# Attention scores in float32r, with rounded copies of query and key, and another order on ScalarE

### What is the reference?

```python
qh = q.reshape(B, h, dq, Lq)           # q = layernorm(x); B = 4, h = 8, dq = 64, Lq = 512
kh = k.reshape(B, h, dq, Lk)           # k = v = ctx, Lk = 512
qk = jnp.einsum('bhdq,bhdl->bhql', qh, kh) * scale
sm = jax.nn.softmax(qk, axis=-1)
ret = jnp.einsum('bhql,bhdl->bhdq', sm, vh)
x = x + jnp.tanh(g_xattn[1]) * ret     # after reshaping; gamma is a factor of ret
x = x + jnp.tanh(g_ffn[1]) * L1_ffn(layernorm(x))
```

### What does the change do?

- Query and key are each split into a part rounded to float32r (hi) and the rest (lo), in two buffers each. A score is three float32r matmuls (hi by hi, hi by lo, lo by hi) in place of one in fp32, for each head.
- POOL makes the rounded key and both rests; DVE makes the rounded query from ACT's query.
- ACT computes both exponentials of pair u + 1 ahead of its copy of the transposes of pair u.
- The load of a key tile waits for the split of the tile before in that buffer, not for its scores.

```diff
--- before.py
+++ after.py
@@ -271,6 +271,10 @@
         lowT_lo = sb(first_part, "lowT_lo", [P, P], F32R)
         res = sb(first_part, "res", [P, 2 * D])
         xq = sb(attention, "xq", [P, 2 * D])
+        xq_hi = sb(attention, "xq_hi", [P, 2 * D], F32R)
+        xq_lo = sb(attention, "xq_lo", [P, 2 * D], F32R)
+        k_hi = sb(attention, "k_hi", [P, 2 * D], F32R)
+        k_lo = sb(attention, "k_lo", [P, 2 * D], F32R)
         negm = sb(attention, "negm", [P, RING])
         prob = sb(attention, "prob", [P, RING * S])
         pT = sb(attention, "pT", [P, 2 * RING * S])
@@ -317,6 +321,7 @@
         hT_ones = sem("hT_ones")
         k_raw, v_raw = ([sem(f"{n}{i}") for i in range(2)] for n in ("k_raw", "v_raw"))
         xq_ready, q_stats, q_shift = map(sem, ("xq_ready", "q_stats", "q_shift"))
+        k_split, q_split, xq_hi_done = map(sem, ("k_split", "q_split", "xq_hi_done"))
         s_score, pT_ready, av_ready, inv_psum = (
             [sem(f"{n}{r}") for r in range(2)] for n in ("s_score", "pT_ready", "av_ready", "inv_psum"))
         pT_psum = [sem(f"pT_psum{h}") for h in range(2)]
@@ -472,8 +477,7 @@
             def attend(t):
 
                 n = tile(t.k, t.c + 2)
-                for r in range(2):
-                    sp.wait_ge(s_score[r], KT * (t.i + 1))
+                sp.wait_ge(k_split, 2 * (t.i + 1))
                 keys(n)
                 for r in range(2):
                     sp.wait_ge(av_ready[r], KT * (t.i + 1))
@@ -616,6 +620,25 @@
                 pool.wait_ge(rstd_ready, 2 + NT1 + t + 1)
                 shift_of(t % 2).then_inc(q_shift, 1)
 
+            def split_keys(t):
+
+                raw, hi, lo = (buf(z, t % 2) for z in (kraw, k_hi, k_lo))
+                pool.wait_ge(k_raw[t % 2], 16 * (t // 2 + 1))
+                if t >= 2:
+                    for r in range(2):
+                        pool.wait_ge(s_score[r], KT * (t - 1))
+                pool.tensor_copy(hi, raw).then_inc(k_split, 1)
+                pool.wait_ge(k_split, 2 * t + 1)
+                pool.tensor_tensor(lo, raw, f32(hi), ALU.subtract).then_inc(k_split, 1)
+
+            def split_queries(t):
+
+                pool.wait_ge(xq_hi_done, t + 1)
+                if t >= 2:
+                    for r in range(2):
+                        pool.wait_ge(s_score[r], KT * (t - 1))
+                pool.tensor_tensor(buf(xq_lo, t % 2), buf(xq, t % 2), f32(buf(xq_hi, t % 2)), ALU.subtract).then_inc(q_split, 1)
+
             def add_attention(t):
 
                 pool.wait_ge(av_done, t + 1)
@@ -628,12 +651,17 @@
             second(1)
             query_scale(0)
             query_scale(1)
+            split_keys(0)
+            split_queries(0)
             first(2)
             first(3)
             second(2)
             pool.wait_ge(w_hi_done, 3)
             pool.tensor_tensor(w_lo[:, w_half(1)], wraw[:, w_half(1)], f32(w_hi[:, w_half(1)]), ALU.subtract).then_inc(w_lo_done, 1)
             for t in range(TT):
+                if t + 1 < TT:
+                    split_keys(t + 1)
+                    split_queries(t + 1)
                 if t + 2 < TT:
                     query_scale(t + 2)
                 first(t + 4)
@@ -795,6 +823,7 @@
                 if t.c >= 2:
                     for r in range(2):
                         sc.wait_ge(s_score[r], KT * (t.i - 1))
+                    sc.wait_ge(q_split, t.i - 1)
                 sc.activation(buf(xq, t.b), xtile(t.i), ACT.Identity, scale=rstd[:, t.b:t.b + 1],
                               bias=shift[:, t.b:t.b + 1]).then_inc(xq_ready, 1)
 
@@ -825,12 +854,11 @@
             def step4(k, u):
                 if there(k, u + 1):
                     exponent(k, u + 1, 0)
+                    exponent(k, u + 1, 1)
+                if there(k, u):
+                    probs(k, u)
                 if u % KT == 1 and there(k, u - 2):
                     factors(tile(k, u // KT - 1))
-                if there(k, u):
-                    probs(k, u)
-                if there(k, u + 1):
-                    exponent(k, u + 1, 1)
                 if u % KT == 0 and there(k, u - KT) and there(k, u + KT):
                     query(tile(k, u // KT + 1))
 
@@ -1204,6 +1232,13 @@
                 v.sem_inc(stats_seen, 1)
                 v.bn_aggr(mv[:, 2 * t.b:2 * t.b + 2], st[:, 6 * t.b:6 * t.b + 6]).then_inc(stats_ready, 1)
 
+            def query_hi(t):
+                v.wait_ge(xq_ready, t.i + 1)
+                if t.c >= 2:
+                    for r in range(2):
+                        v.wait_ge(s_score[r], KT * (t.i - 1))
+                v.tensor_copy(buf(xq_hi, t.b), buf(xq, t.b)).then_inc(xq_hi_done, 1)
+
             def score_max(k, u, r):
                 m = 2 * u + r
                 v.wait_ge(s_score[r], 8 * k + (u + 1))
@@ -1244,6 +1279,8 @@
                     probs(k, u)
                 if u % KT == 1 and there(k, u - 2):
                     attention(tile(k, u // KT - 1))
+                if u % KT == 0 and there(k, u - KT) and there(k, u + KT):
+                    query_hi(tile(k, u // KT + 1))
                 if u % KT == 3 and there(k, u):
                     inverse_sums(tile(k, u // KT))
                 if u % KT == 1 and there(k, u) and there(k, u + 8):
@@ -1261,6 +1298,8 @@
             for c in range(2):
                 query_stats(tile(0, c))
                 query_mean(tile(0, c))
+            for c in range(2):
+                query_hi(tile(0, c))
             for u in range(-2, 8):
                 step4(0, u)
             with v.Fori(1, HEADS // 4 - 1) as k:
@@ -1534,11 +1573,14 @@
 
                 t, i = tile(k, u // KT), u % KT
                 if i == 0:
-                    pe.wait_ge(k_raw[t.b], 16 * (t.r + 1))
-                    pe.wait_ge(xq_ready, t.i + 1)
-                for r in range(2):
-                    pe.matmul(score_bank(u, r), xq[head(r), t.b * D + i * P:t.b * D + (i + 1) * P],
-                              kraw[head(r), t.b * D:(t.b + 1) * D], start=True, stop=True).then_inc(s_score[r], 1)
+                    pe.wait_ge(k_split, 2 * (t.i + 1))
+                    pe.wait_ge(q_split, t.i + 1)
+                for n, (q, key) in enumerate(((xq_hi, k_hi), (xq_hi, k_lo), (xq_lo, k_hi))):
+                    for r in range(2):
+                        ins = pe.matmul(score_bank(u, r), q[head(r), t.b * D + i * P:t.b * D + (i + 1) * P],
+                                        key[head(r), t.b * D:(t.b + 1) * D], start=n == 0, stop=n == 2)
+                        if n == 2:
+                            ins.then_inc(s_score[r], 1)
 
             def transposed(k, u):
 
```

### Where does the old version spend its time?

How to read it: one execution, slowest core, us unless ns; L and a number is a source line. 1 busy time by engine, 2 the same in 40 slices (tenths; PEclk the granted TensorE clock), 3 DMA queues, 4 the chain that set the end, 5 groups by cost and what they waited for, 6 DMA issues and landing times.

```text
span 755.0 us, 16658 instructions
## 1 busy us (share of the span) xinstructions
PE 632.1 (84%) x4871; PEld 483.6 (64%) x4872; DVE 504.2 (67%) x975; ACT 421.5 (56%) x886; POOL 337.1 (45%) x396
## 2 busy tenths in 40 slices
PE   2499999938538999999999917888889888778997
PEld 2388888835336878878788703666566666556775
DVE  8545555317875888888888835777777777654653
ACT  4133333313656778787877726767767767643320
POOL 4422222048257677777777436344535351132200
PEclk9999999978857999999999977999999999998999
DMA  6156766449584233233232254534353431000112
GB/s 224 56 163 214 229 214 212 152 79 140 157 310 130 89 107 105 90 112 97 97 110 85 83 122 89 98 76 95 76 103 70 98 69 43 2 1 29 56 57 84
DMA packets 35103, 83.44 MB, mean 111 GB/s; under 512 B 4413, under 2 KB 4413, under 8 KB 34302
## 3 DMA queue, kind: packets, MB, share of 16 engines
q1 hardware_dynamic: 23518, 55.24, 21.6%
q0 software_dynamic: 11552, 27.79, 18.3%
HBM read 59.43 MB, written 23.59 MB: 110 GB/s over the span
## 4 chain that ended last, share of the span: by engine, by line
PE 66%; DVE 10%; issue 8%; POOL 5%; DMA 5%; ACT 5%; ACTq 1%; DVEq 0%; POOLq 0%; SPq 0%
PE bank L1365 38%; PE bank L1571 7%; PE bank L1554 5%; PE bank L1517 4%; PE bank L1356 4%; DMA xs<-y_dram,row 3%; PE bank L1540 3%; POOL xs L544 3%; ACT prob L810 3%; PE bank L1584 2%; POOL id L380 1%; PE bank L1491 1%; DVE hT_lo L1165 1%; DVE st L961 1%; DVE from_e L942 1%
## 5 line engine op out<-in xcount | busy, mean ns | idle before, releaser
L584 POOL TENSOR_TENSOR w_lo<-w,w_hi 128x352 fp32r<-128x352 f32 x117 | 107.3, 946 | 50.3 <-ACT w_hi L747 50.2
L810 ACT ACTIVATE prob<-bank,negm 128x512 f32<-128x512 f32 x128 | 87.8, 686 | 33.2 <-DVE negm L1210 33.1
L544 POOL DMA_INDIRECT xs<-y_dram,row x48 | 75.9, 1581 | 50.8 <-DMA y_dram<-ysb 35.6
L1540 PE MATMUL bank<-kraw,xq 64*128 64x512 f32 x256 | 72.4, 640 | 16.3 <-ACT xq L798 16.3
L1210 DVE TENSOR_REDUCE negm<-bank 128x1 f32<-128x512 f32 x128 | 81.7, 680 | 5.5 <-PE bank L1540 4.6
L747 ACT ACTIVATE w_hi<-w 128x704 fp32r x78 | 61.8, 793 | 34.6 <-PE bank L1365 28.6
L523 POOL TENSOR_SCALAR ve<-mv 128x1 f32<-128x1 f32 x51 | 9.6, 189 | 152.6 <-DVE mv L1205 89.5
L1217 DVE COPY pT<-bank 128x512 f32<-128x512 f32 x64 | 44.0, 688 | 45.8 <-PE bank L1554 45.7
L1554 PEld LDWEIGHTS bank<-ident,prob 64*128 64x128 f32 x1024 | 38.4, 140 | 55.5 <-issue 55.5
L1554 PE MATMUL bank<-ident,prob 64*128 64x64 f32 x1024 | 46.1, 230 | 22.7 <-ACT prob L810 22.7
L1571 PEld LDWEIGHTS bank<-pT,vraw 128*64 128x64 f32 x1024 | 56.1, 137 | 11.4 <-issue 11.4
(11 more groups left out here) (239 smaller groups left out, 1663.7 us busy)
## 6 DMA issues: line engine op xcount, KB each, us to landing
y_dram<-ysb SPq DMA_DIRECT2D x58, 256.0 KB, 2.1
w<-w1T_in SPq DMA_DIRECT2D x8, 704.0 KB, 4.5
craw<-ctxT_in SPq DMA_DIRECT2D x4, 1024.0 KB, 8.1
xs<-x_in SPq DMA_DIRECT2D x8, 512.0 KB, 5.0
xn_dram<-xn SPq DMA_DIRECT2D x4, 1024.0 KB, 5.0
kraw<-ctx_in SPq DMA_DIRECT2D x16, 256.0 KB, 2.6
vraw<-ctxT_in SPq DMA_DIRECT2D x16, 256.0 KB, 2.7
out<-res SPq DMA_DIRECT2D x16, 256.0 KB, 2.0
```

The source lines that it names most:

```text
L544: pool.indirect_dma_start(out=xs[:, t * D:(t + 1) * D], out_offset=None, in_=y_dram, in_offset=bass.IndirectOffsetOnAxis(ap=row, axis=0), ...
L584: pool.tensor_tensor(buf(w1_lo, i, H2), first_weights(e, i), f32(buf(w1_hi, i, H2)), ALU.subtract).then_inc(w1_lo_pool, 1)
L810: sc.activation(prob[:, j * S:(j + 1) * S], score_bank(u, r), ACT.Exp, bias=negm[:, j:j + 1], accum_out=esum[:, i:i + 1]).then_inc(s_exp, 1)
L1540: pe.matmul(score_bank(u, r), xq[head(r), t.b * D + i * P:t.b * D + (i + 1) * P], kraw[head(r), t.b * D:(t.b + 1) * D], start=True, stop=T ...
```

### What were the times without the change?

| | |
|---|---|
| time, median of 3 runs | 755.52 us (753.62 to 756.76) |
| time of the profiled execution | 756.73 us |
| its span | 755.0 us |
| PE busy | 632.1 us (84%) |
| DVE busy | 504.2 us (67%) |
| ACT busy | 421.5 us (56%) |
| POOL busy | 337.1 us (45%) |
| busy in the 40 us from 540: PE, DVE, ACT, POOL | 35.92, 30.45, 28.66, 16.95 us |

### What happened to the run time?

Run time went up by 2.7%.

| | before | after |
|---|---|---|
| time, median | 754.60 us (4 runs) | 776.40 us (4 runs, 775.18 to 777.39) |
| ratio | | 1.0274, 95% interval 1.025 to 1.0297 |
| profiled execution, its span | 756.73, 755.0 us | 777.39, 775.6 us |
| PE, DVE, ACT, POOL busy | 632.1, 504.2, 421.5, 337.1 us | 627.2, 511.6, 420.7, 388.4 us |

The account below looks back on a forecast made before the run. It took TensorE, held to GpSimd's path from a tile's statistics to its rounded query while gathers last, to bound the attention. Tiles save 10.5 us, the start loses 8: 755.5 - 10.5 + 8 = 753 us, range 741 to 768.

Parts of the forecast that it names:

- the length of a tile: Steady attention: GpSimd's 11.2 us path from statistics to rounded query makes a tile about 11.6 us while gathers last, then 10.8.
- the other way that was named: GpSimd's operations each 0.4 us dearer, VectorE's query wait not hidden: tile 12.4 us, start adds 10, 768 us; no chance given.
- GpSimd's new work: Every attention tile: one copy and two subtractions of 512 columns on GpSimd, estimated at 4.5 us in all.
- The shorter scores: Attention scores: six float32r instructions replace a pair's four fp32 ones, saving 0.2 us a pair if head halves still overlap.
- ScalarE's new order: Steady attention: transposes get their exponentials up to 0.5 us earlier in every second pair; without other limits, tile some 10.8 us.
- The start: Before the first scores: key and query splits, some 5 us, and second tile's splits queued behind gathers and subtraction; 8 us lost.

### Why was the prediction wrong?

The forecast was 753 us, from 741 to 768: 10.5 us saved in the attention's tiles, 8 lost at its start. The kernel went from 754.60 to 776.40 us.

**The main cause.** VectorE's rounding of the next query waits for ScalarE's query, and it stood in VectorE's queue in front of the maxima on which the next exponentials wait. VectorE sat 19.9 us in twelve tiles there, in the change's trace. With the same instruction moved behind these maxima and nothing else, the kernel took 761.87 us in place of 776.40: 14.5 of the 21.8 us (15.6 if each is taken against the kernel before beside it). With ScalarE's old order, in which one of a pair's exponentials stands behind the copy of the transposes, the same move is worth 22.8 us, from 782.69 to 759.87. The rest of the loss is in the main the late start, below. The Trainium skill, page "PSUM — Partial Sum Buffer", section "Engine vs sequencer instructions", says that the queues of ScalarE, VectorE and GpSimd are "strict FIFO". The traces agree: the maxima started 0.40 us after the rounding did, at 510.66 us, though their scores had been ready for more than 2 us.

**The step that failed** was the length of a tile: about 11.6 us while gathers last, with GpSimd's path from statistics to query as the limit. A tile took 13.28 us (12.35 before). The prediction looked for the engine with the most new work. GpSimd waited 46.8 us of 160 for statistics in the change, and with its load unchanged the tile came down to 12.22 us when the rounding was moved. VectorE's wait for the query had no term in the sum; it was put at nothing there without a reason, and stood only in the other way that was named. The limit was the ring of VectorE and ScalarE, each of which waits in order for the other: VectorE 1.67 us for the query, ScalarE 1.31 us for the maxima behind it, and VectorE's wait for the row of inverse sums, with which it scales the attention's output, was 16.5 us in 160 where it is 8.4 with the rounding moved. VectorE did have 2.18 us of idle time at this place in the kernel before, but it lay behind the maxima, and the rounding was put in front. Nor was this wait all that kept the tile from 11.6 us: without it tiles took 12.22 us, and 12.07 with ScalarE's old order, so that the forecast saving was too large as well. A slower TensorE clock was not what made the tiles long: at a granted clock of 1.00 the tile from 506.35 us took 13.00 us and the one from 519.35 us 13.72.

**The other way that was named** had this wait in it, "VectorE's wait for the query is not hidden", beside dearer GpSimd operations, for 768 us. This part of it was what happened, though the forecast did not count on it. Its size was not right: a tile of 12.4 us was said and 13.28 measured, and GpSimd's operations weren't dearer.

**GpSimd's new work**, one rounding copy of the key and two subtractions of 512 columns, was put at 4.5 us a tile; it measured 1.32, 1.33 and 1.27 us, 3.9 in all.

**The shorter scores** were real, though smaller: 0.2 us a pair was said. The scores and the start of what follows them are 1.03 us apart before (540.73 to 541.76) and 0.91 after (540.64 to 541.55), so 0.12 us, or some 0.5 us for the four pairs of a tile. In the change this was lost under VectorE's wait. With the rounding moved a tile took 12.22 us and with ScalarE's old order as well 12.07, against 12.35 before: 0.28 us a tile at best. The forecast's 1.4 us, from a tile of 12.2 to one of 10.8 us, never came.

**ScalarE's new order** was counted as a gain, with the shorter scores down to a tile of 10.8 us. Alone, with fp32 scores, it changed nothing: 755.88 against 755.71 us. Beside VectorE's wait for the query it took 6.3 us off (782.69 to 776.40), and without that wait it may cost 2.0 us (761.87 against 759.87), which the intervals don't settle. It wasn't the cause of the loss. It moves the row of inverse sums behind the exponentials and the copy, for which VectorE waits 8.2 us in thirteen tiles, in time in which it was idle before.

**The start** was put at 8 us. VectorE takes a reciprocal of the exponential sums at the end of each tile. The first tile's came 9.2 us later in the trace, of which 2.1 were late ahead of the changed part, so 7 remain; in the kernel with the rounding moved, whose statistics were not late, it was 7.3 us. Splitting the first keys and queries earlier gave 3.1 us back, or 2.8 us in the kernel with the rounding moved (1.8 us against the kernel before beside it). The size of this term held. Its account left one thing out: the splits also put off the gather that the third query's statistics wait for, and these stand ahead of maxima in VectorE's queue (466.44 us before, 471.53 after, 2.1 of the difference again from ahead of the changed part).

**What stays open.** With the rounding moved and the splits early, 4.4 us are left against the kernel before, and the trace puts 3.5 us of them down to a late gather at the start; no run tested that. The kernel with the rounding moved and ScalarE's old order had the shortest tile, 12.07 us, and lost by its start; with the early splits added, or with a start that leaves the gathers where they were, it was not tried. From the fourth on, the change's tiles take 13.0 and 13.5 to 13.7 us by turns, and two tiles make one turn of the loop. With the rounding moved the two differ by 0.2 us only. Why the turn costs more in the change is open.

### What carries over to other kernels?

An instruction that waits for another engine is placed by what stands behind it in its own queue, not by the idle time that the engine has in all: read in the timeline on which side of the idle time the critical instruction is. Where two engines feed each other in order, a wait of one comes back as a wait of the other (1.67 and then 1.31 us here), so count the ring, not the load. A larger total of waits is not yet a cost, though: with ScalarE's new order alone its wait for the maxima rose from 25.5 to 40.9 us and the kernel's time stayed. And before arithmetic is made cheaper on the busiest engine, see what the steady stage waits for: of 0.5 us saved in each tile's scores, 0.28 at most reached the tile here, and only when the rounding stood behind the maxima.

### What did the hardware show that was not expected?

The same rounding of 128x512 on VectorE, from and to the on-chip memory SBUF, took from 0.43 to 1.51 us. From the timeline of the kernel with float32r scores and ScalarE's old order, a long one:

```profile
550.85 1.27 POOL L632 TENSOR_TENSOR k_lo<-kraw,k_hi 128x512 fp32r<-128x512 f32 x1
551.03 1.37 DVE L1241 CAST xq_hi<-xq 128x512 fp32r<-128x512 f32 x1 [1.65 <-ACT xq L827]
```

It starts 0.18 us after GpSimd's subtraction and ends 0.28 us after that. In the tile at 521.72 us the two start 0.17 us apart (521.55 and 521.72), and it took 1.39 us. GpSimd's rounding copy of the key does the same, as in the kernel with the rounding moved and ScalarE's old order, where five roundings took 0.81 to 0.87 us:

```profile
505.31 1.24 POOL L630 CAST k_hi<-kraw 128x512 fp32r<-128x512 f32 x1
505.96 0.87 DVE L1241 CAST xq_hi<-xq 128x512 fp32r<-128x512 f32 x1 [0.28 <-ACT xq L827]
```

This one ends 0.28 us after the copy. That kernel's tiles are the shortest even so; behind this rounding VectorE was idle for 1.04 us. The Trainium skill, page "SBUF — State Buffer", section "Terms", has the two engines share a port pair that one holds for a whole instruction while the loser "fully blocks". These rows agree with it; no run here took GpSimd's operation away to show it. In the change the roundings of the steady stage caught at most the last 0.3 us of GpSimd's addition or copy and took 0.43 to 0.58 us. That may be part of why it ran more evenly than the kernel with the old order, where four took 1.37 to 1.39 us; that was only argued.

The clock: in the change's trace PE had 0.58 of its full clock in the mean, between its two levels of 1.2 and 2.4 GHz, from 546 to 550 us in the middle of the attention, behind a wait of 1.18 us at 544.69; transposes took 1.08 us there and 0.71 elsewhere. The same wait at 517.99 us was followed by no such fall, and the tile with the fall took 13.73 us, no longer than one at the full clock (13.72): here the lower clock cost the tile nothing that shows. In the kernel before it was 1.00 from 480 to 660 us.

GpSimd's copy with rounding took as long as its subtraction of two inputs, 1.32 against 1.33 us in the change's steady stage, but 0.61 us the first time, at 458.08 us. Why is open.
